# Retention values as full-array split products, with copies of 64 rows, and a new order of the instruction streams

### What is the reference?

```python
V = jnp.einsum('bsh,nhd->bnsd', X, W_V)
ret = jnp.einsum('bnsd,bntd->bnst', Q, K) * D[None]
Y = jnp.einsum('bnst,bntv->bnsv', ret, V)
Yn = (Y - mean_per_head) / sqrt(var_per_head + 1e-5) * gn_weight + gn_bias
x = _layernorm(x + (silu(X @ W_G) * Yn) @ W_O)
kh = (k @ Wk.T)            # context keys, one per group of four heads
attn = softmax(qh @ kh.T / sqrt(8))
x = _layernorm(x + (attn @ vh) @ Wfc.T + bfc)
x = _layernorm(x + gelu(x @ w1_q.T + b1) @ w2_q.T + b2)    # w1_q, w2_q ternary
```

### What was edited?

- The centred value weight is split into a high part (one ScalarE copy of 128x512) and a low part (one VectorE subtraction), in the same arrays as the other weights. The values of a tile of 128 tokens are then six full-array products of 128x128 by 256 columns, instead of sixteen of 128x64 by 128 columns. Token rows of two sequences now lie one below the other, so four copies of 64 rows (two before) put them where the retention product reads them.
- The lists of calls of all four engines are in another order. The maxima of both halves of the heads come ahead of the two shifts; the context keys of block 0 come ahead of the second retention scores, and those of block 1 ahead of `ret_out(1)`; several casts, ternary products, transposes and exponentials move by a few places.

```diff
-        w_values = sb("w_values", [P, KC, 2, D // 2])
             def values(n, half):
+                done(eng, "xTl", n)
                 if n == 1:
-                    landed(eng, "xT1_in")
                     done(eng, "q_terms", n)
-                eng.wait_ge(S["wv"], 1)
-                o = banks[n][1].rearrange("p t c -> p (t c)")
-                for seq in (2 * half, 2 * half + 1):
-                    for kc in range(KC):
-                        for par in range(2):
-                            mm = eng.matmul(o[par * SEQ:(par + 1) * SEQ, seq * P:(seq + 1) * P],
-                                            xT_in[n][:, kc, seq * SEQ:(seq + 1) * SEQ], w_values[:, kc, par, :],
-                                            start=(kc == 0), stop=(kc == KC - 1), tile_position=(0, par * SEQ))
+                eng.wait_ge(S["wv_lo"], 1)
+                toks = slice(half * P, (half + 1) * P)
+                mm = split_product(banks[n][1][:, half, :],
+                                   [(a[n][:, kc, toks], w[:, WV, kc, :])
+                                    for a, w in ((T_lo, w_hi), (T_hi, w_lo), (T_hi, w_hi)) for kc in range(KC)])
...
@@ TensorE list
+            values(1, 0)
             ret_values(0, 0)
-            values(1, 0)
             ret_values(0, 1)
             values(1, 1)
             variances(0)
+            ctx_keys(0)
             ret_scores(1)
-            ctx_keys(0)
             ret_out(0)
...
             cross_scores(0, 0)
+            ctx_keys(1)
             ret_out(1)
-            ctx_keys(1)
...
             shift_transposes(1, 1, 0)
             shift_transposes(1, 1, 1)
             prob_values(1, 0, 1)
-            x2_transposes(0)
             shift_transposes(1, 1, 2)
             shift_transposes(1, 1, 3)
-            feed_forward(0, 0)
+            x2_transposes(0)
             prob_values(1, 1, 0)
             prob_values(1, 1, 1)
+            feed_forward(0, 0)
...
@@ ScalarE
-            def value_weight():
-
+            def value_weight_high():
                 eng.wait_ge(S["vc"], 1)
-                src = big[:, 2, :, :].rearrange("p k (h a d) -> p k h a d", a=2, d=HD)
-                for par in range(2):
-                    mm = copy(w_values[:, :, par, :].rearrange("p k (h d) -> p k h d", d=HD), src[:, :, :, par, :])
-                mm.then_inc(S["wv"], 1)
+                copy(w_hi[:, WV, :, :], big[:, 2, :, :]).then_inc(S["wv_hi"], 1)
...
-                for par in range(2):
-                    rows = slice(par * SEQ, (par + 1) * SEQ)
-                    o = v_pad[n][rows, :, :].rearrange("p s (h a d) -> p (s h) a d", a=2, d=HD)[:, :, par, :]
-                    mm = copy(o, banks[n][1][rows, :, :].rearrange("p t (h d) -> p (t h) d", d=HD))
+                for b in range(2):
+                    src = banks[n][1][b * SEQ:(b + 1) * SEQ, :, :].rearrange("p t (h a d) -> p t h a d", a=2, d=HD)
+                    for par in range(2):
+                        o = v_pad[n][par * SEQ:(par + 1) * SEQ, :, :]\
+                            .rearrange("p (t b) (h a d) -> p t b h a d", b=2, a=2, d=HD)
+                        mm = copy(o[:, :, b, :, par, :], src[:, :, :, par, :])
                 mm.then_inc(S["v_par"], 1)
...
-            value_weight()
+            value_weight_high()
+            input_high("cT", 0)
+            cross_query_high()
             key_parities(0)
             value_parities(0)
+            cross_key_high()
             gate_tanh(0)
-            cross_query_high()
-            cross_key_high()
-            input_high("cT", 0)
-            input_high("cT", 1)
             gate_tanh(1)
...
@@ VectorE
+            def value_weight_low():
+                eng.wait_ge(S["wv_hi"], 1)
+                eng.tensor_tensor(w_lo[:, WV, :, :], big[:, 2, :, :], w_hi[:, WV, :, :], ALU.subtract)\
+                   .then_inc(S["wv_lo"], 1)
...
             sine_term(0, 1)
+            value_weight_low()
             gate_weight_low()
             swap_pairs(1, 1)
...
             softmax_max(0, 0, 0)
+            softmax_max(0, 0, 1)
             softmax_shift(0, 0, 0)
-            softmax_max(0, 0, 1)
             softmax_shift(0, 0, 1)
...
-            softmax_max(1, 1, 1)
+            softmax_shift(1, 1, 1)
             norm_apply(0, 2, 0)
             norm_apply(0, 2, 1)
-            softmax_shift(1, 1, 1)
             normalize(1, 0)
+            ternary(1, 0)
+            ternary(1, 1)
             low_part("x2T", 0)
-            ternary(1, 0)
             normalize(1, 1)
-            ternary(1, 1)
```

More of the change, by code:

```diff
@@ L191, in build @@
             kv_in  wo_in gn_in ones_in wfc_in b1_in w1_in w2_in bias_in centre_in x_store
-            w_hi w_lo w_glo w_late w_zero x_zero w_gn w_abs w_abs_all w_thr w_sign w_quant1 w_quant2 vc wv
+            w_hi w_lo w_glo w_late w_zero x_zero w_gn w_abs w_abs_all w_thr w_sign w_quant1 w_quant2 vc wv_hi wv_lo
             xTh xTl q k q_swap k_swap k_terms q_terms k_rot q_rot k_par g th gp v v_par r rm av sqd yg gate_wd gate_bd
@@ L590, in _ @@
             cross_scores(0, 1)
+            weight_means(0)
             shift_transposes(0, 0, 2)
             shift_transposes(0, 0, 3)
-            weight_means(0)
             x1_transposes(1)
             prob_values(0, 0, 0)
+            prob_values(0, 0, 1)
+            cross_queries(1)
             shift_transposes(0, 1, 0)
             shift_transposes(0, 1, 1)
-            cross_queries(1)
-            prob_values(0, 0, 1)
             cross_scores(1, 0)
@@ L604, in _ @@
             prob_values(0, 1, 1)
-            weight_means(1)
             shift_transposes(1, 0, 0)
             shift_transposes(1, 0, 1)
+            weight_means(1)
             cross_scores(1, 1)
@@ L830, in _ @@
             head_rstd(0)
+            cross_keys(0, 0)
             value_parities(1)
+            cross_keys(0, 1)
             weight_signs(0)
-            cross_keys(0, 0)
-            cross_keys(0, 1)
             squares(1)
             norm_rstd(0, 1)
+            input_high("cT", 1)
             cross_values()
@@ L841, in _ @@
             cross_queries(0)
+            cross_keys(1, 0)
+            cross_keys(1, 1)
+            weight_sizes(0)
             cross_values_spread(0)
+            exponent(0, 0, 0)
             cross_values_spread(1)
-            weight_sizes(0)
-            cross_keys(1, 0)
-            exponent(0, 0, 0)
             exponent(0, 0, 1)
-            cross_keys(1, 1)
             norm_rstd(1, 1)
@@ L853, in _ @@
             weight_signs(1)
-            exponent(0, 1, 0)
-            exponent(0, 1, 1)
             cross_queries(1)
             weight_logs(0, 0)
+            exponent(0, 1, 0)
             weight_inverses(0, 0)
+            exponent(0, 1, 1)
             exponent(0, 1, 2)
@@ L862, in _ @@
             weight_logs(0, 1)
+            exponent(1, 0, 0)
             weight_inverses(0, 1)
-            exponent(1, 0, 0)
             exponent(1, 0, 1)
@@ L872, in _ @@
             weight_inverses(1, 0)
-            high_part("x2T", 0)
             exponent(1, 1, 2)
             exponent(1, 1, 3)
+            high_part("x2T", 0)
             weight_logs(1, 1)
@@ L879, in _ @@
             gelu(0, 0)
+            gelu(0, 1)
             gelu_high(0)
-            gelu(0, 1)
             gelu_high(1)
@@ L1086, in _ @@
             gate_product(0)
-            key_sum(1)
             decayed(0, 0)
             decayed(0, 1)
+            key_sum(1)
+            gate_product(1)
             input_low("cT", 0)
-            gate_product(1)
             gated(0)
-            input_low("cT", 1)
             normed(0)
@@ L1097, in _ @@
             norm_sum(0, 1, 0)
+            norm_sum(0, 1, 1)
             norm_stats(0, 1, 0)
-            norm_sum(0, 1, 1)
             norm_stats(0, 1, 1)
@@ L1102, in _ @@
             norm_moments(0, 1, 1)
-            gated(1)
             norm_apply(0, 1, 0)
@@ L1106, in _ @@
             low_part("x1T", 0)
+            input_low("cT", 1)
+            gated(1)
             normed(1)
             softmax_max(0, 0, 0)
+            softmax_max(0, 0, 1)
             softmax_shift(0, 0, 0)
-            softmax_max(0, 0, 1)
             softmax_shift(0, 0, 1)
@@ L1117, in _ @@
             norm_moments(1, 1, 1)
-            softmax_max(0, 1, 0)
             thresholds(0)
@@ L1121, in _ @@
             norm_apply(1, 1, 1)
+            softmax_max(0, 1, 0)
+            softmax_max(0, 1, 1)
+            low_part("x1T", 1)
             softmax_shift(0, 1, 0)
-            low_part("x1T", 1)
-            softmax_max(0, 1, 1)
             softmax_shift(0, 1, 1)
@@ L1128, in _ @@
             softmax_max(1, 0, 0)
+            softmax_max(1, 0, 1)
             softmax_shift(1, 0, 0)
-            softmax_max(1, 0, 1)
             softmax_shift(1, 0, 1)
             ternary(0, 1)
+            thresholds(1)
             normalize(0, 1)
-            thresholds(1)
             softmax_max(1, 1, 0)
+            softmax_max(1, 1, 1)
```

(12 more changed lines are left out.)

### What does the profiler show before the change?

The page is one execution under the profiler, slowest core; times in us unless marked ns, Lnnn a source line. Parts: engine busy times, 40 slices in busy tenths (PEclk is TensorE's granted clock), DMA queues, the critical chain, the costliest instruction groups (busy, mean ns, idle before and its releaser), DMA issues.

```text
span 96.8 us, 2507 instructions; the slowest of 8 cores (94.5 to 96.8 us)
## 1 busy us (share of the span) xinstructions
PE 80.8 (83%) x1016; PEld 67.0 (69%) x1016; DVE 73.8 (76%) x129; ACT 58.7 (61%) x110; POOL 26.0 (27%) x34
## 2 busy tenths in 40 slices
PE   0594999999998997794959969999499899999910
PEld 0454999899777884483749557676297798999900
DVE  3024999869669974499999899999870697689880
ACT  3316207495889947769449778435643998268340
POOL 7100016539999200000182000000500073620000
PEclk9999999999999999999999999999999999999995
DMA  2989999810000003289000000000000000000023
GB/s 39 201 226 273 298 324 307 304 68 0 7 0 0 7 3 81 54 308 327 13 0 7 0 0 0 7 0 0 0 0 7 0 0 0 0 0 7 19 90 108
DMA packets 5226, 7.47 MB, mean 77 GB/s; under 512 B 1248, under 2 KB 3424, under 8 KB 4960
## 3 DMA queue, kind: packets, MB, share of 16 engines
q1 hardware_dynamic: 4928, 7.06, 24.7%
q10 hardware_dynamic: 288, 0.26, 0.8%
HBM read 6.53 MB, written 0.52 MB: 73 GB/s over the span
## 4 chain that ended last, share of the span: by engine, by line
PE 56%; DVE 21%; DMA 6%; ACT 6%; issue 6%; SPq 1%; DVEq 0%
PE pair L289 10%; PE big L276 8%; PE pair L556 8%; DMA heads_a<-in_wkq 6%; DVE e_max L1020 6%; PE pair L330 4%; DVE heads_a L1031 4%; PE pair L478 4%; PE pair L428 4%; PE pair L500 3%; PE big L289 3%; PE pair L271 3%; PE big L460 2%; DVE bn L993 2%; PE big L357 2%
## 5 line engine op out<-in xcount | busy, mean ns | idle before, releaser
L767 ACT ACTIVATE heads_b<-pair 128x512 f32<-128x512 f32 x16 | 8.7, 594 | 5.5 <-PE pair L478 5.5
L1020 DVE TENSOR_REDUCE e_max<-big 128x16 f32<-128x1024 f32 x8 | 9.7, 1210 | 1.3 <-PE big L460 1.3
L1031 DVE TENSOR_TENSOR heads_a<-big,e_max 128x1024 f32<-128x1024 f32 x8 | 9.8, 1222 | 0.2
L478 PE MATMUL pair<-ident,heads_a 128*128 128x128 f32 x64 | 8.7, 278 | 0.8 <-issue 0.7
L478 PEld LDWEIGHTS pair<-ident,heads_a 128*128 128x128 f32 x64 | 6.9, 142 | 2.7 <-issue 2.7
L556 PE MATMUL pair<-w2q,w_lo 128*128 128x256 f32 x32 | 8.5, 300 | 0.0
L1219 POOL TENSOR_TENSOR x<-x_in,b_sb 128x256 f32<-128x256 f32 x4 | 3.3, 848 | 19.1 <-DVE x_in L1011 19.1
L556 PE MATMUL pair<-w2q,w_hi 128*128 128x256 f32 x32 | 7.9, 282 | 0.0
L1219 POOL TENSOR_TENSOR x_b<-x,bfc_sb 128x256 f32<-128x256 f32 x4 | 3.0, 762 | 16.3 <-DMA b_sb<-in_b 16.0
L276 PE MATMUL big<-T_lo,w1q 128*128 128x256 f32 x32 | 6.8, 295 | 0.0
L299 PE MATMUL big<-xT_in,heads_a 128*128 128x256 f32 x8 | 3.8, 651 | 3.5 <-DMA heads_a<-in_wkq 3.5
(11 more groups left out here) (138 smaller groups left out, 215.8 us busy)
## 6 DMA issues: line engine op xcount, KB each, us to landing
w_raw<-in_w SPq DMA_DIRECT2D x2, 1024.0 KB, 8.4
cT_in<-in_ct SPq DMA_DIRECT2D x2, 256.0 KB, 7.3
x_in<-in_x SPq DMA_DIRECT2D x2, 256.0 KB, 9.9
out<-x_b SPq DMA_DIRECT2D x4, 128.0 KB, 1.8
heads_a<-in_wkq ACTq DMA_DIRECT2D x2, 128.0 KB, 3.1
xT_in<-in_xt SPq DMA_DIRECT2D x2, 128.0 KB, 2.9
heads_a<-in_wkq SPq DMA_DIRECT2D x1, 256.0 KB, 6.1
xT_in<-in_xt SPq DMA_DIRECT2D x1, 256.0 KB, 6.1
```

Of the source, the lines that this page charges most:

```text
L478: mm = eng.transpose(turn_bank[r % 2][:, q // 2, q % 2 * P:(q % 2 + 1) * P], flat[:, (4 * r + q) * P:(4 * r + q + 1) * P], ident[:, :])
L767: eng.activation(pT[i % 2][:, r, :, :, :].rearrange("p a b c -> p (a b c)"), turn_bank[r % 2].rearrange("p a b -> p (a b)"), ACT.Exp, scal ...
L1020: eng.tensor_reduce(e_max[n][:, heads], score_rows(half), AX.X, ALU.max).then_inc(S["xm"], 1)
L1031: eng.tensor_tensor(e_sb[i % 2][:, heads, :], score_rows(half), bcast(e_max[n][:, heads], 2, SEQ), ALU.subtract).then_inc(S["xd"], 1)
```

### How fast was the old version?

| | before |
|---|---|
| time, median of 3 runs | 98.85 us (98.3 to 99.58) |
| profiled execution, its own time | 98.61 us |
| its span, slowest core (core 6; the cores: 94.5 to 96.8) | 96.8 us |
| mean granted TensorE clock of the cores | 0.989 to 1.000 |
| PE busy | 80.8 us, 83% |
| DVE busy | 73.8 us, 76% |
| ACT busy | 58.7 us, 61% |
| POOL busy | 26.0 us, 27% |
| chain that ended last | PE 56%, DVE 21%, DMA 6%, ACT 6%, issue 6% |

### What happened to the run time?

The kernel now needs 1.4% less time.

| | before | after |
|---|---|---|
| time, median (6 runs each) | 99.39 us (98.3 to 100.5) | 97.56 us (97.21 to 97.78) |
| ratio to before | | 0.9855, 95% interval 0.9811 to 0.9899 |
| ratio, second measure (12 runs, before 98.4 us) | | 0.9928, interval 0.9892 to 0.9963 |
| profiled execution, its own time | 98.61 us | 97.78 us |
| its span, slowest core | 96.8 us | 96.0 us (core 5) |

Some executions of any kernel here fall into a slower state, and the ratios leave them out, among them the two longest of the kernel before in the first measure (100.22 and 100.5 us), so 0.9855 is not the quotient of the two medians in the table.

The account below looks back on a forecast made before the run. TensorE was taken to set the pace to about 40 us, VectorE from the first cross scores to about 70, then TensorE again. Terms: -0.7 - 0.4 + 0.2 = -0.9 us, so 97.9 us, range 96.3 to 99.6.

Parts of the forecast that it names:

- Shorter products, 0.48 us a block: Value products on TensorE: twelve full-array products take 1.42 us where 32 narrow ones took 1.90, 0.48 us off for block 0.
- The split of the weight costs nothing: Value weight: copy then subtraction, 0.66 + 0.68 us, end at about 15.85 us, just when TensorE comes free at 15.87.
- 0.7 us at the first maximum: Stretch up to the first cross scores: 0.7 us of the gain was expected to reach them.
- Copies of 64 rows, 1.6 us where two took 1.2: Value rows: four copies at an estimated 0.4 us take 1.6 us, not 1.2, hidden behind the retention scores.
- strongest way to the other side: ScalarE holds up retention scores, VectorE's late low part idles TensorE: 2.5 us more than gained, 101.0 us; over 2% slower 0.13.
- 0.4 us more from the filled wait in VectorE's stretch: After the first cross scores: a shift fills the 0.39 us wait for the norm's root, last shift 0.4 us earlier.
- new waits: Term of the sum: 0.2 us added back for waits that the change brings in.
- other work in front of the feed-forward products: Two ternary products of 1.27 us each delay the low part; TensorE does the probability products before the feed-forward product.
- From there the work is the same: From the second cross output on: TensorE sets the pace again, with the same work as before.

### Why was the prediction right, and which of its steps were not?

The forecast was 97.9 us for a kernel of 98.85 us, 0.9 us less. The measured change is 1.4% less, 0.7% in a second measure. The total was right, and in part by luck: one step missed on the way (the price of splitting the weight), a gain in the stage behind the second cross output was not forecast (0.60 us), and a loss at the end was not either (0.95 us).

**Main cause.** The gain is made ahead of the first cross maximum, by the shorter value products together with the new order around them. From the end of the centred value weight to the first cross maximum it took 26.69 us before and 25.92 us after (median of the cores). Behind it the changes in the three later stages, -0.19, -0.60 and +0.94 us, nearly cancel. With the new products on the old lists the first stage took 27.26 us and the kernel's time was 0.9988 of before; with the new lists and the old products 27.30 us and 1.0109. With the new products, the new lists up to the first cross scores and the old ones behind them, the time was 0.9861, the whole gain of the change (0.9855). And with the new products and only two calls moved (the next values ahead of the first retention products on TensorE, the key sum behind the first decay products on VectorE) it was 0.9914, with 26.54 us in that stage; the whole change measured 0.9928 beside it.

**Why neither part does it alone.** Each ran into a place where VectorE and GpSimd hold each other up. The products alone: where VectorE's subtraction of the gate weight fell into GpSimd's sum (six cores, 1.38 to 1.58 us for it), the first maximum came at 27.24 to 27.45 us; where it mostly escaped (1.07 and 0.81 us), at 26.47 and 26.24. The order alone: where VectorE's last step ahead of the output product fell behind a subtraction of GpSimd (five cores, 1.65 us for it), 27.3 to 27.6 us; where it did not (three cores, 0.85 us), 26.3 to 26.6. So each part is worth up to about 0.4 us without its collision (26.69 to 26.24 and 26.28 us), and both together, which meet the first collision but not the second, are worth 0.77. The time of 1.0109 is not explained by this alone: the traced execution of that kernel was its shortest, 98.27 us.

**Shorter products, 0.48 us a block: nearly held.** The products of block 0 filled 1.50 us of TensorE where they had filled 1.9, so 0.40 us.

**"The split of the weight costs nothing": missed.** This step took the 0.68 us of the second subtraction as the whole price and found it idle time. TensorE waited 0.55 us for it (on seven of eight cores). And it pushed the subtraction of the gate weight behind the start of a GpSimd sum: on the slowest core before, VectorE's started first, at 14.64 and GpSimd's at 14.81, and VectorE took 0.68 us and GpSimd 1.67; on the slowest core after, GpSimd's started first, at 14.33, and took 1.27 us and VectorE 1.38. So the split costs VectorE 0.6 + 0.7 us = 1.3 us, and with the old order that made the decay products late: 7.99 us behind the centred weight, not 7.03. That is why the products alone gain nothing. The forecast also came to 0.7 us at the first maximum without giving the order any part in it; the two moved calls showed that the order is what lets it through.

**Copies of 64 rows, 1.6 us where two took 1.2: held.** They took 1.53 us. ScalarE comes on the chain only where a weight is late: it now casts the cross-query weight ahead of the key copies and waits for its DMA, 0 to 0.6 us on five cores, 1.22, 1.66 and 2.11 us on three. On those three the decay products came 7.59, 7.80 and 8.47 us behind the centred weight (7.39 in the median) and the first maximum at 26.77, 26.35 and 27.00 us. The forecast's strongest way to the other side was that ScalarE holds up the retention scores. They waited only on the last of the three, 0.35 us; what ScalarE held up there was the gate product that VectorE makes ahead of the decay products (1.00 us on that core). The most that it cost was 1.08 us over the others' 25.92, not the 2.5 us that it needed.

**0.7 us at the first maximum: held in its size**, 0.77 us in the median of the cores, but not in its parts: the split was to cost nothing and the order to give nothing.

**0.4 us more from the filled wait in VectorE's stretch, less 0.2 us for new waits: held in sum,** 0.19 us. The 0.39 us wait for the root did go. On the least disturbed core the second cross output started 33.90 us behind the first maximum before and 33.52 us after; in the median of the cores it is 34.12 and 33.93 us. The rest goes to the normalisation of block 1 on VectorE: alone it takes 0.72 to 0.74 us, and it was longer than that on four of eight cores before (1.14 to 1.62 us) and on seven of eight after (0.85 to 1.62 us), beside GpSimd's bias additions. The forecast had also put other work in front of the feed-forward products while VectorE makes the ternary products. That missed: those ran beside GpSimd too and took 3.38 us for two, where one had taken 1.27 us, and TensorE waited 0.99 us for the low part behind them.

**"From there the work is the same": missed, by a gain of 0.60 us and then a loss of 0.95.** The products are the same, but their time is not. From the second cross output to the feed-forward of block 1 it took 8.75 us before and 8.15 after. TensorE runs the same products in this stretch in both kernels, and gaps between them of at most 0.2 us each are closed. This belongs to the later half of the new order: with the new order and the old products it was 8.16 us, with the new products and the old order 8.75. Which calls close the gaps was not taken apart.

In the last stage, GpSimd's bias addition for block 1 now stands behind the root of the last norm of block 0 and started at 87.39 us, though its input was ready at 80.3 us (end of the normalisation, same core). There it ran beside VectorE's last cast and subtraction: 0.96 and 1.10 us where the others take 0.42 and 0.69. TensorE waited 0.90 us for them, and the last stage went from 8.19 to 9.13 us. With that one call put back it was 8.18 us, and the kernel's time fell to 0.9816 of before. So about as much as the change wins in all was lost at the end.

The stages of the trace add up to 0.56 us less than before, and 0.65 us in a second trace of the change; the time fell by 0.7 and 1.4 us. Part of the difference can be that the time is that of the slowest of eight cores: a core whose centred weight is done late gains 1.1 us up to the first maximum (26.69 to 25.58 us), not 0.77. The three traced executions took 98.61 us before and 97.78 and 97.62 after. What the first measure's 1.4% has beyond that was not found.

### What carries over to other kernels?

Shorter work on the busiest engine pays only as far as the engines that feed it keep up: look at what the added preparation delays, call by call, and move calls that nothing waits for (here one key sum) behind those that TensorE waits for.

Before moving a call of GpSimd, or moving VectorE's calls against it, write down which VectorE instructions with all their operands in SBUF it would then overlap. A call that costs nothing on GpSimd can cost 0.7 to 0.95 us on the path; one moved GpSimd call, put back, brought 0.4 to 1.1%, as much as the whole change brought (0.7 to 1.4%).

### What did the runs show of the hardware?

VectorE and GpSimd hold each other up when both work on SBUF. Where one of them started 0.16 us or more ahead, the second paid: GpSimd 1.67 us instead of 1.28 when it started 0.17 us behind, VectorE 1.38 us instead of 0.68 when it started 0.44 us behind, and 1.65 instead of 0.85 for another instruction when it started 0.16 us behind. Where several instructions follow each other on both, both can pay: two bias additions of GpSimd took 2.40 us instead of 1.41 beside two ternary products of VectorE that took 3.38 instead of 2.55. The same normalisation of two tiles on VectorE, on two cores of one run of the kernel before:

```profile
46.91 0.72 DVE L1011 TENSOR_SCALAR x<-x,bn,rstd 128x256 f32<-128x256 f32 x2
...
47.82 1.62 DVE L1011 TENSOR_SCALAR x<-x,bn,rstd 128x256 f32<-128x256 f32 x2
47.84 1.46 POOL L1219 TENSOR_TENSOR x_b<-x,bfc_sb 128x256 f32<-128x256 f32 x2 [16.61 <-DMA b_sb<-in_b]
```

On core 0 (first line) GpSimd's bias additions were at 44.76 to 46.18 us; on core 1 (the other two lines) they started at 47.84 us, since the bias landed later, and ran beside it. VectorE took 1.62 us instead of 0.72 there, though its first instruction started 0.02 us ahead, and GpSimd 1.46 us where its next two additions took 1.43. Core 1 then took 51.77 us from the first maximum to the last product and core 0 took 50.83. So a DMA that does not stand in the core's chain moves its end by 0.9 us, and cores of one kernel differ by such overlaps: 50.8 to 51.8 us before, 50.8 to 51.7 after.

Instructions of VectorE that read one operand from PSUM were not held up. In the changed kernel the gate product (gate from SBUF, the other operand from PSUM) took 0.67 us inside a GpSimd instruction's time:

```profile
24.19 2.56 POOL L1233 TENSOR_SCALAR gate<-gate,gn_b 128x256 f32<-128x256 f32 x2
24.69 0.67 DVE L947 SCALAR_TENSOR_TENSOR gate<-gate,pair 128x512 f32<-128x512 f32 x1
```

The Trainium skill, in "SBUF — State Buffer", section "Who interferes with whom", says the same as a rule: a VectorE instruction with two SBUF inputs contends with a GpSimd instruction that reads SBUF, copies, casts and tensor_scalar can too, and one with at most one SBUF input outside the fast modes does not; "Issue order, not op shape, decides who blocks." The traces here agree: 0.68 against 1.38 us for the subtraction with two SBUF inputs, 0.42 against 0.96 us for the cast, 0.67 us for the product that reads PSUM.
